# The last output of a two-sequence group: one signal and two stores, or two signals and four stores

## The chip, the cores and the metric

The kernel runs on one core of a Trainium2 chip. The metric is device time in microseconds (us) of one execution. The median of 3 runs of the kernel before is 265.75 us (264.99 to 266.22).

## The reference, cut to what matters

A conditioned sequence layer works on x of 16 sequences x 256 steps x 256 features. A condition vector gives shift, scale and gate for each sequence. First comes a state-space part (normalise, project to 64 complex states, scan over time, project back, gate, add), and then a feed-forward part:

```
y = y + gate_a[:, None] * a_y
y_norm = _ln(y) * (1 + scale_c[:, None]) + shift_c[:, None]
y_mod = y_norm * (1 + scale_ff[:, None]) + shift_ff[:, None]
h = jax.nn.gelu(y_mod @ W1 + b1)          # 256 -> 1024
ff_y = h @ W2 + b2                        # 1024 -> 256
return y + gate_ff[:, None] * ff_y
```

Everything is float32. Each product is made of three matmuls on a high and a low part of both operands.

## The kernel before

The 16 sequences go in NG = 8 groups of SEQ = 2, so one group is 512 columns (2 x 256 steps). Features lie across the 128 partitions, in ND = 2 halves d = 0, 1. The hidden 1024 features are NF = 8 tiles f = 0 to 7.

Each engine runs a list of steps written out by hand; a loop over k holds the steady state, in which the engines work on several groups at once. Semaphores join the lists.

- `f1(g, f)` on TensorE makes hidden tile f of group g in `ps_h`; ScalarE (`gelu`, L795 and L796) turns it into `h` and `hh`; VectorE (`low_h`, L527) makes `hl`, the low part.
- `f2(g, f)` on TensorE adds tile f's share of the second layer into `ps_ff`. Its loop over d issues three matmuls (L973, L974, L975, the helper `split_product`) into `ps_ff[:, 0, :]` and then three into `ps_ff[:, 1, :]`. The last of the six signals `f2_done`.
- `make_out(g)` on VectorE waits for all eight tiles of its group, then runs four instructions (L536), one for each sequence and half of the features: `y = ps_ff * gate + y`. After the two halves of one sequence it signals `out_made`.
- SyncE (the SP queue) first issues the loads, then waits for `out_made` and stores sequence after sequence (L287), both halves of the features in one transfer of 256 KB. It ends with a wait for all stores.
- GpSimd's `add_last_bias` (L330) has added the gated bias to y before, and signals `y1b_made`.

For the last group, g = 7, nothing of a later group is left to be done: after `f2(7, 7)` come only the four VectorE instructions and two stores.

Of the kernel before, what the change touches and what calls it, by code (L numbers as in the profile page):

```python
# [7 lines left out]
ALU = mybir.AluOpType  # L8
# [20 lines left out]
SCALE_A, SHIFT_A, GATE_A, SHIFT_F, SCALE_F, GATE_F, SCALE_C, SHIFT_C = range(0, 16, 2)  # L29


def cond_seq_kernel(nc, pk_in, bt_in, cab_in, wall_in, xr_in, xt_in, w1_in, w2_in, out):


    NB, L, D = 16, 256, 256
    S, F = 64, 1024
    SEQ = 2
    GT = SEQ * L
    NG = NB // SEQ
    NT = GT // P  # L40
    TS = L // P
    ND = D // P
    NF = F // P
# [9 lines left out]
    with ExitStack() as ctx:  # L53
        def sb(name, shape, dt=F32):
            return ctx.enter_context(nc.sbuf_tensor(name, shape, dt))

        def sem(name):
            return ctx.enter_context(nc.semaphore(name))

        ps_h = ctx.enter_context(nc.psum_tensor("ps_h", [P, 2, GT], F32))  # L60
        ps_ff = ctx.enter_context(nc.psum_tensor("ps_ff", [P, ND, GT], F32))
# [20 lines left out]
        mod = sb("mod", [P, NM, NB])  # L82
# [24 lines left out]
        y = sb("y", [P, NG, ND, GT])  # L107
# [34 lines left out]
        stored = sem("stored")  # L142
# [55 lines left out]
        y1b_made = sem("y1b_made")  # L198
# [6 lines left out]
        h_high = sem("h_high")  # L205
        h_low = sem("h_low")
        f2_done = sem("f2_done")
        out_made = sem("out_made")

        HIGH, LOW = slice(0, S), slice(S, P)  # L210
        VEC_CONSTS, POOL_CONSTS, MOD_STEPS, ROT = 9, 3, 6, 4
# [3 lines left out]
        def slot(s):  # L215
            return slice((s % SEQ) * L, (s % SEQ + 1) * L)
# [11 lines left out]
        def y_cols(s, d):  # L228
            return y[:, s // SEQ, d, slot(s)]

        def of(table, t, s):
            return table[:, t, s:s + 1]
# [12 lines left out]
        @block.sync  # L245
        def _(sp):
            def load_rows(k, g, i0, i1):
                if g >= XR:
                    sp.wait_ge(xn_made, TS * SEQ * (g - XR + 1))
                sp.dma_start(xs[:, g % XR, i0 * TS:i1 * TS, :].rearrange("p (s j) d -> p s (j d)", j=TS),  # L250
                             xr_in[SEQ * g + i0:SEQ * g + i1].rearrange("s p c -> p s c")).then_inc(x_loaded[k], 16)

            def load_columns(g):
                sp.dma_start(y[:, g], xt_in[g]).then_inc(xt_loaded[g], 16)

            def load_wall(i, a, b):
                sp.dma_start(wall[:, a:b], wall_in[:, a:b]).then_inc(wall_loaded[i], 16)

            def load_w1(i):
                half = slice(2 * i, 2 * i + 2)  # L260
                sp.dma_start(w1[:, half], w1_in[:, half]).then_inc(w1_loaded[i], 16)

            def load_w2(i):
                half = slice(4 * i, 4 * i + 4)
                sp.dma_start(w2[:, half], w2_in[:, half]).then_inc(w2_loaded[i], 16)

            load_rows(0, 0, 0, 1)
            load_wall(0, SCALE_A, SHIFT_A)
            load_rows(1, 0, 1, 2)
            load_wall(1, SHIFT_A, GATE_A)  # L270
            load_wall(2, GATE_A, SHIFT_F)
            load_w1(0)
            load_rows(2, 1, 0, 2)
            load_columns(0)
            load_wall(3, SHIFT_F, NM)
            load_w1(1)
            load_w2(0)
            load_w2(1)
            load_rows(3, 2, 0, 2)
            load_columns(1)  # L280
            for g in range(2, NG):
                if g + 1 < NG:
                    load_rows(g + 2, g + 1, 0, 2)
                load_columns(g)
            for s in range(NB):
                sp.wait_ge(out_made, s + 1)
                sp.dma_start(out[s // SEQ, :, :, slot(s)], y[:, s // SEQ, :, slot(s)]).then_inc(stored, 16)  # L287
            sp.wait_ge(stored, 16 * NB)

        @block.gpsimd  # L290
        def _(pool):
# [105 lines left out]
        def _(dve):  # L397
# [127 lines left out]
            def low_h(g, f):  # L525
                dve.wait_ge(h_high, NF * g + f + 1)
                dve.tensor_tensor(hl[:, f % HS, :], h[:, f % HS, :], hh[:, f % HS, :].bitcast(F32), ALU.subtract)\  # L527
                   .then_inc(h_low, 1)

            @of_group  # L530
            def make_out(g):
                dve.wait_ge(f2_done, NF * (g + 1))
                for s in (SEQ * g, SEQ * g + 1):
                    dve.wait_ge(y1b_made, s + 1)
                    for d in range(ND):
                        last = dve.scalar_tensor_tensor(out=y_cols(s, d), in0=ps_ff[:, d, slot(s)],  # L536
                                                        scalar=of(mod, GATE_F + d, s), in1=y_cols(s, d), op0=ALU.mult,
                                                        op1=ALU.add)
                    last.then_inc(out_made, 1)

            def low_w1(c):
                dve.wait_ge(w1_high, c + 1)
# [27 lines left out]
            def make_rest():  # L570
# [38 lines left out]
                op1=ALU.add))  # L609
# [5 lines left out]
                op1=ALU.add))  # L615
# [4 lines left out]
                op1=ALU.add))  # L620
# [10 lines left out]
                op0=ALU.mult, op1=ALU.add))  # L631
# [42 lines left out]
                op1=ALU.subtract))  # L674
# [6 lines left out]
                op1=ALU.add))  # L681
# [18 lines left out]
                op1=ALU.add).then_inc(ct_made, 1)  # L700
# [50 lines left out]
            for k in range(3, NG + 3):  # L751
# [12 lines left out]
                low_v(k - 2, 0)  # L764
                low_v(k - 2, 1)
                make_out(k - 3)
                make_y1(k - 1, 0)
                low_h(k - 2, 0)
# [202 lines left out]
        def _(pe):  # L971
            def split_product(dst, wh, wl, ah, al, start, stop):
                pe.matmul(dst, wl, ah, start=start, stop=False)  # L973
                pe.matmul(dst, wh, al, start=False, stop=False)  # L974
                return pe.matmul(dst, wh, ah, start=False, stop=stop)  # L975
# [16 lines left out]
            @of_group  # L992
            def f2(g, f):
                if f == 0 and g >= 1:
                    pe.wait_ge(out_made, SEQ * g)
                pe.wait_ge(h_low, NF * g + f + 1)
                for d in range(ND):
                    cs = slice(d * P, (d + 1) * P)
                    last = split_product(ps_ff[:, d, :], w2h[:, f, cs], w2l[:, f, cs], hh[:, f % HS, :], hl[:, f % HS, :],
                                         f == 0, f == NF - 1)  # L1000
                last.then_inc(f2_done, 1)

            @of_group
            def turn_x(g, i):
# [127 lines left out]
            f1(0, 1)  # L1132
            f1(0, 2)
            f2(0, 0)
            sum_drive(2, 0)
            f1(0, 3)
            f1(0, 4)
            sum_drive(2, 1)
            f2(0, 1)
            f1(0, 5)  # L1140
            f2(0, 2)
            f1(0, 6)
            f2(0, 3)
# [81 lines left out]
```

## Time and profile before

| | |
|---|---|
| median of 3 runs | 265.75 us (264.99, 265.75, 266.22) |
| the profiled execution's own time | 266.57 us |
| its span, first to last instruction | 264.8 us |
| outside the span | 1.8 us |
| TensorE busy | 243.9 us, 92% of the span |
| VectorE, ScalarE, GpSimd busy | 191.3, 180.3, 88.0 us |
| mean granted clock of TensorE | 0.980 |

The span begins with the first instruction and ends with the last one. Every time in the views is counted from its start. The durations below come from the one profiled execution.

### The profile page before, as it was taken

To read this page: it belongs to the slowest core of one execution; us is meant where nothing else is said; L and a number is where in the kernel's file an instruction comes from. 1 tells how busy PE (TensorE), PEld (TensorE's weight loads), DVE (VectorE), ACT (ScalarE), POOL (GpSimd) and SP (SyncE) were. 2 spreads that over 40 slices of the span, in tenths; PEclk is the share of its full clock that TensorE was granted. 3 is DMA by queue.
4 is the path that set the end of the run, shared out by engine and by line. 5 is a ranking of instruction groups with operands and counts; after the bars stand their busy time and mean duration, and the time that the engine had idled before them with its cause. 6 is when DMAs were issued, how large, how long until landed. Compare 5 with 4: busy or idle time off the path is not lost.

```text
span 264.8 us, 3765 instructions
## 1 busy us (share of the span) xinstructions
PE 243.9 (92%) x1220; PEld 207.5 (78%) x1220; DVE 191.3 (72%) x460; ACT 180.3 (68%) x336; POOL 88.0 (33%) x139
## 2 busy tenths in 40 slices
PE   2898823999999999999999999999999999999993
PEld 2898823988888888888888888888888888887882
DVE  4889789796965997599848986798769865235322
ACT  3397168689849794979498857896589835667430
POOL 3629738730180309030911172025408201500000
PEclk9999995799999999999999999999999999999999
DMA  6999700410020001000020002000200020002002
GB/s 211 418 401 399 301 2 1 183 58 1 0 79 2 0 0 53 30 0 1 1 81 0 0 2 79 1 2 1 79 0 2 0 79 0 4 0 79 0 2 79
DMA packets 9299, 17.44 MB, mean 66 GB/s; under 512 B 832, under 2 KB 5056, under 8 KB 9152
## 3 DMA queue, kind: packets, MB, share of 16 engines
q1 hardware_dynamic: 8848, 16.78, 17.0%
q10 hardware_dynamic: 432, 0.43, 0.5%
q8 instruction: 10, 0.16, 0.3%
q14 instruction: 9, 0.07, 0.1%
HBM read 13.01 MB, written 4.19 MB: 65 GB/s over the span
## 4 chain that ended last, share of the span: by engine, by line
PE 86%; DVE 5%; ACT 2%; DMA 2%; issue 2%; POOL 1%; SPq 0%; DVEq 0%; POOLq 0%; ACTq 0%
PE ps_h L973 11%; PE ps_ff L973 11%; PE ps_h L975 11%; PE ps_ff L975 11%; PE ps_h L974 11%; PE ps_ff L974 11%; PE ps_p L1013 4%; PE ps_p L973 3%; PE ps_p L975 3%; PE ps_p L974 3%; PE ps_q L1062 3%; PE ps_q L1052 3%; DMA wall<-in_wall 2%; ACT yn L848 1%; PE ps_h L1069 1%
## 5 line engine op out<-in xcount | busy, mean ns | idle before, releaser
L795 ACT ACTIVATE h<-ps_h,pk 128x512 f32<-128x512 f32 x64 | 44.3, 692 | 49.0 <-PE ps_h L975 42.6
L527 DVE TENSOR_TENSOR hl<-h,hh 128x512 fp32r<-128x512 f32 x64 | 43.9, 687 | 25.0 <-ACT hh L796 24.8
L973 PE MATMUL ps_h<-vh,w1l 128*128 128x512 f32 x128 | 51.6, 403 | 0.0
L973 PE MATMUL ps_ff<-hh,w2l 128*128 128x512 f32 x128 | 51.5, 403 | 0.0
L975 PE MATMUL ps_h<-vh,w1h 128*128 128x512 f32 x128 | 50.2, 392 | 0.0
L975 PE MATMUL ps_ff<-hh,w2h 128*128 128x512 f32 x128 | 50.2, 392 | 0.0
L974 PE MATMUL ps_h<-vl,w1h 128*128 128x512 f32 x128 | 50.0, 390 | 0.0
L974 PE MATMUL ps_ff<-hl,w2h 128*128 128x512 f32 x128 | 49.9, 390 | 0.0
L796 ACT ACTIVATE hh<-ps_h,pk 128x512 fp32r<-128x512 f32 x64 | 43.9, 687 | 0.0
L314 POOL TENSOR_TENSOR var_b<-mv_b,ln_eps 128x4 f32<-128x4 f32 x8 | 1.9, 243 | 81.8 <-DVE mv_b L514 81.8
L975 PEld LDWEIGHTS ps_ff<-hh,w2h 128*128 128x128 f32 x128 | 24.0, 188 | 5.6
L975 PEld LDWEIGHTS ps_h<-vh,w1h 128*128 128x128 f32 x128 | 24.0, 188 | 5.6
L974 PEld LDWEIGHTS ps_ff<-hl,w2h 128*128 128x128 f32 x128 | 24.1, 188 | 4.6
L973 PEld LDWEIGHTS ps_h<-vh,w1l 128*128 128x128 f32 x128 | 24.1, 188 | 4.6 <-ACT hh L796 0.6
L973 PEld LDWEIGHTS ps_ff<-hh,w2l 128*128 128x128 f32 x128 | 24.1, 188 | 4.3
L974 PEld LDWEIGHTS ps_h<-vl,w1h 128*128 128x128 f32 x128 | 24.1, 188 | 4.2
L330 POOL TENSOR_SCALAR y<-y,gate_b 128x256 f32<-128x256 f32 x32 | 22.4, 710 | 0.0
L425 DVE SCALAR_TENSOR_TENSOR ul<-ps_p,mod,uh 128x256 fp32r<-128x256 f32 x32 | 13.9, 477 | 11.6 <-ACT uh L808 11.6
L308 POOL TENSOR_SCALAR xn<-xs,neg_a,rstd_a 128x256 f32<-128x256 f32 x32 | 22.1, 700 | 0.3
L536 DVE SCALAR_TENSOR_TENSOR y<-ps_ff,mod,y 128x256 f32<-128x256 f32 x32 | 13.3, 477 | 9.8 <-PE ps_ff L975 9.8
L295 POOL TENSOR_TENSOR var_a<-mv_a,ln_eps 128x4 f32<-128x4 f32 x8 | 2.5, 316 | 51.0 <-DVE mv_a L417 51.0
L808 ACT ACTIVATE uh<-ps_p,mod 128x256 fp32r<-128x256 f32 x32 | 13.5, 480 | 8.2 <-PE ps_p L1013 8.2
(145 smaller groups left out, 459.4 us busy)
## 6 DMA issues: line engine op xcount, KB each, us to landing
y<-in_xt SPq DMA_DIRECT2D x8, 512.0 KB, 10.6
out_y<-y SPq DMA_DIRECT2D x16, 256.0 KB, 2.5
xs<-in_xr SPq DMA_DIRECT2D x7, 512.0 KB, 12.3
wall<-in_wall SPq DMA_DIRECT2D x1, 1280.0 KB, 10.8
w<-in_w SPq DMA_DIRECT2D x2, 512.0 KB, 9.5
h<-in_w SPq DMA_DIRECT2D x2, 512.0 KB, 13.3
wall<-in_wall SPq DMA_DIRECT2D x3, 256.0 KB, 5.9
xs<-in_xr SPq DMA_DIRECT2D x2, 256.0 KB, 4.3
```

Of the source, the lines that this page charges most:

```text
L308: pool.tensor_scalar(xn[:, t, :], x_rows(s, j), neg_a[:, t:t + 1], rstd_a[:, t:t + 1], ALU.add, ALU.mult).then_inc(xn_made, 1)
L330: last = pool.tensor_scalar(y_cols(s, d), y_cols(s, d), of(gate_b2, d, s), 1.0, ALU.add, ALU.mult)
L425: dve.scalar_tensor_tensor(out=ul[:, d, slot(s)], in0=bank(ps_p, s, d), scalar=of(mod, SCALE_A + d, s), in1=uh[:, d, slot(s)].bitcast(F32) ...
L527: dve.tensor_tensor(hl[:, f % HS, :], h[:, f % HS, :], hh[:, f % HS, :].bitcast(F32), ALU.subtract)\
L536: last = dve.scalar_tensor_tensor(out=y_cols(s, d), in0=ps_ff[:, d, slot(s)], scalar=of(mod, GATE_F + d, s), in1=y_cols(s, d), op0=ALU.mul ...
L795: act.activation(h[:, f % HS, :], ps_h[:, f % 2, :], ACT.Gelu_apprx_tanh, bias=vec(V_B1 + f))
L796: act.activation(hh[:, f % HS, :], ps_h[:, f % 2, :], ACT.Gelu_apprx_tanh, bias=vec(V_B1 + f))\
L808: last = act.activation(uh[:, d, slot(s)], bank(ps_p, s, d), ACT.Copy, scale=of(mod, SCALE_A + d, s))
L973: pe.matmul(dst, wl, ah, start=start, stop=False)
L974: pe.matmul(dst, wh, al, start=False, stop=False)
L975: return pe.matmul(dst, wh, ah, start=False, stop=stop)
L1013: last = pe.transpose(bank(ps_p, s, d)[:, j * P:(j + 1) * P], xn[:, tile_of(i, j), d * P:(d + 1) * P], ident[:, :])
```

## The change

For the last group only:

- `f2(7, 7)` signals after the three matmuls of half d = 0, and again after those of half d = 1, on a semaphore of its own (`last_f2_done`). `f2_done` then ends at 63, and no step waits for more.
- `make_out(7)` goes by halves: it waits for the first signal, makes half 0 of both sequences, waits for the second signal, makes half 1 of both sequences. Each of the four instructions signals `last_out_made`.
- SyncE stores each of the four pieces by itself, 128 KB each.
- For the other groups the order of instructions and signals is that of before.

```diff
-            for s in range(NB):
+            for s in range(NB - SEQ):
                 sp.wait_ge(out_made, s + 1)
                 sp.dma_start(out[s // SEQ, :, :, slot(s)], y[:, s // SEQ, :, slot(s)]).then_inc(stored, 16)
-            sp.wait_ge(stored, 16 * NB)
+            for d in range(ND):
+                for i in range(SEQ):
+                    sp.wait_ge(last_out_made, SEQ * d + i + 1)
+                    sp.dma_start(out[NG - 1, :, d, slot(i)], y[:, NG - 1, d, slot(i)]).then_inc(stored, 16)
+            sp.wait_ge(stored, 16 * (NB + SEQ))
...
+            def add_ff(s, d):
+                return dve.scalar_tensor_tensor(out=y_cols(s, d), in0=ps_ff[:, d, slot(s)], scalar=of(mod, GATE_F + d, s),
+                                                in1=y_cols(s, d), op0=ALU.mult, op1=ALU.add)
+
             @of_group
             def make_out(g):
+                if g == NG - 1:
+                    dve.wait_ge(y1b_made, NB)
+                    for d in range(ND):
+                        dve.wait_ge(last_f2_done, d + 1)
+                        for s in (SEQ * g, SEQ * g + 1):
+                            add_ff(s, d).then_inc(last_out_made, 1)
+                    return
                 dve.wait_ge(f2_done, NF * (g + 1))
...
                     last = split_product(ps_ff[:, d, :], w2h[:, f, cs], w2l[:, f, cs], hh[:, f % HS, :], hl[:, f % HS, :],
                                          f == 0, f == NF - 1)
-                last.then_inc(f2_done, 1)
+                    if g == NG - 1 and f == NF - 1:
+                        last.then_inc(last_f2_done, 1)
+                if g < NG - 1 or f < NF - 1:
+                    last.then_inc(f2_done, 1)
```

The end of SyncE's list before: each of the 16 stores takes 256 rows of 256 numbers.

```order
L254 DMA y<-in_xt 128x1024
L250 DMA xs<-in_xr 128x2x512 [waits xn_made]
L254 DMA y<-in_xt 128x1024 x2
L287 DMA out_y<-y 256x1x256 [waits out_made] x16
L53 UNCONDITIONAL_BRANCH [waits stored]
```

The same place of the changed kernel, whose lines are numbered two or more higher:

```order
L256 DMA y<-in_xt 128x1024
L252 DMA xs<-in_xr 128x2x512 [waits xn_made]
L256 DMA y<-in_xt 128x1024 x2
L289 DMA out_y<-y 256x1x256 [waits out_made] x14
L293 DMA out_y<-y 128x256 [waits last_out_made] x4
L53 UNCONDITIONAL_BRANCH [waits stored]
```

The last two stores have become four of 128 rows of 256 numbers; nothing else of this list has moved.

The end of VectorE's list before, from the last group's eight `low_h` on (`y1b_made` is GpSimd's signal, `f2_done` TensorE's):

```order
L527 TENSOR_TENSOR hl<-h,hh 128x512 [waits h_high] x8
L536 SCALAR_TENSOR_TENSOR y<-ps_ff,mod,y 128x256 [waits y1b_made,f2_done]
L536 SCALAR_TENSOR_TENSOR y<-ps_ff,mod,y 128x256
L536 SCALAR_TENSOR_TENSOR y<-ps_ff,mod,y 128x256 [waits y1b_made]
L536 SCALAR_TENSOR_TENSOR y<-ps_ff,mod,y 128x256
L53 UNCONDITIONAL_BRANCH
```

The same place of the changed kernel:

```order
L533 TENSOR_TENSOR hl<-h,hh 128x512 [waits h_high] x8
L537 SCALAR_TENSOR_TENSOR y<-ps_ff,mod,y 128x256 [waits last_f2_done,y1b_made]
L537 SCALAR_TENSOR_TENSOR y<-ps_ff,mod,y 128x256
L537 SCALAR_TENSOR_TENSOR y<-ps_ff,mod,y 128x256 [waits last_f2_done]
L537 SCALAR_TENSOR_TENSOR y<-ps_ff,mod,y 128x256
L53 UNCONDITIONAL_BRANCH
```

There are four instructions of one shape in both. Before, they go by sequence (half 0, half 1, half 0, half 1) behind one wait for TensorE; now they go by half, and the third has a wait for TensorE of its own. TensorE, ScalarE and GpSimd have the same instructions in the same order in both kernels.

## Rows read from the trace of the kernel before

**Rows 1.** The page's first lines: span, then busy us (share of the span) xinstructions

```profile
span 264.8 us, 3765 instructions
PE 243.9 (92%) x1220; PEld 207.5 (78%) x1220; DVE 191.3 (72%) x460; ACT 180.3 (68%) x336; POOL 88.0 (33%) x139
PE 86%; DVE 5%; ACT 2%; DMA 2%; issue 2%; POOL 1%; SPq 0%; DVEq 0%; POOLq 0%; ACTq 0%
```

**Rows 2.** Timeline of 255 to 266 us: start us, us, engine line op out<-in [idle before]

```profile
256.14 0.69 DVE L527 TENSOR_TENSOR hl<-h,hh 128x512 fp32r<-128x512 f32 x1 [2.13 <-ACT hh L796]
...
259.14 0.39 PE L975 MATMUL ps_ff<-hh,w2h 128*128 128x512 f32 x1
...
259.37 0.39 PE L973 MATMUL ps_ff<-hh,w2l 128*128 128x512 f32 x1
...
259.60 0.39 PE L974 MATMUL ps_ff<-hl,w2h 128*128 128x512 f32 x1
...
259.82 0.40 PE L975 MATMUL ps_ff<-hh,w2h 128*128 128x512 f32 x1
260.26 1.66 DVE L536 SCALAR_TENSOR_TENSOR y<-ps_ff,mod,y 128x256 f32<-128x256 f32 x4 [3.43 <-PE ps_ff L975]
261.17 1.32 SPq L287 DMA_DIRECT2D out_y<-y  x2
```

**Rows 3.** Timeline of 262 to 266 us: the last store's issue alone

```profile
261.95 0.53 SPq L287 DMA_DIRECT2D out_y<-y  x1
```

**Rows 4.** Waits of SyncE's queue: us in total, times, longest us

```profile
SPq L53 <- DMA out_y<-y: 1.9, 1, 1.9
```

**Rows 5.** DMA traffic of 261 to 265 us in 40 slices of 0.1 us

```profile
GB/s 0 0 0 0 0 0 0 0 0 0 0 0 0 82 328 348 369 338 328 328 328 267 359 338 348 338 348 358 318 123 0 0 0 0 0 0 0 0 0 0
DMA packets 544, 0.52 MB, mean 131 GB/s; under 512 B 32, under 2 KB 544, under 8 KB 544
```

**Rows 6.** The stores' line L287, whole span: issue ns min/median/max, and landing

```profile
L287 SPq DMA_DIRECT2D out_y<-y x16: 533/534/613, 76.1 to 261.9; - x16
DMA to landing us min/median/max: 2.4/2.5/2.5
```

**Rows 7.** Timeline of 237.5 to 239.9 us, the same place of group 6

```profile
237.57 0.39 PE L975 MATMUL ps_ff<-hh,w2h 128*128 128x512 f32 x1
...
237.80 0.39 PE L973 MATMUL ps_h<-vh,w1l 128*128 128x512 f32 x1
...
238.00 1.66 DVE L536 SCALAR_TENSOR_TENSOR y<-ps_ff,mod,y 128x256 f32<-128x256 f32 x4 [0.94 <-PE ps_ff L975]
238.03 0.39 PE L974 MATMUL ps_h<-vl,w1h 128*128 128x512 f32 x1
```

**Rows 8.** Line L536 from 215 us on: duration ns min/median/max, first and last start

```profile
L536 DVE SCALAR_TENSOR_TENSOR y<-ps_ff,mod,y x8: 474/475/485, 238.0 to 261.4; 128x256 f32<-128x256 f32 x8
```

**Rows 9.** Line L330, GpSimd's last bias, from 215 us on

```profile
L330 POOL TENSOR_SCALAR y<-y,gate_b x4: 472/480/910, 226.8 to 228.6; 128x256 f32<-128x256 f32 x4
```

**Rows 10.** Timeline of SyncE's queue, 0 to 60 us: other issues

```profile
0.72 0.38 SPq L250 DMA_DIRECT2D xs<-in_xr  x1
1.16 0.42 SPq L257 DMA_DIRECT2D wall<-in_wall  x1
...
8.74 3.28 SPq L254 DMA_DIRECT2D y<-in_xt  x1
12.06 0.45 SPq L250 DMA_DIRECT2D xs<-in_xr  x1
12.55 4.67 SPq L254 DMA_DIRECT2D y<-in_xt  x1
...
26.10 0.38 SPq L250 DMA_DIRECT2D xs<-in_xr  x1
26.52 0.47 SPq L254 DMA_DIRECT2D y<-in_xt  x1
...
48.99 0.94 SPq L254 DMA_DIRECT2D y<-in_xt  x2
```

**Rows 11.** DMA traffic of 0.5 to 2.5 us in 40 slices of 0.05 us

```profile
GB/s 0 0 0 0 0 0 0 0 0 0 0 0 0 0 0 0 0 0 0 0 0 0 0 0 123 205 82 41 82 82 41 82 164 128 0 0 0 179 266 271
```

More of the change, by code:

```diff
@@ L207, in cond_seq_kernel @@
         f2_done = sem("f2_done")
+        last_f2_done = sem("last_f2_done")
         out_made = sem("out_made")
+        last_out_made = sem("last_out_made")
         HIGH, LOW = slice(0, S), slice(S, P)
@@ L534, in make_out @@
                     dve.wait_ge(y1b_made, s + 1)
[L535 to L539, printed above, removed]
+                    add_ff(s, 0)
+                    add_ff(s, 1).then_inc(out_made, 1)
             def low_w1(c):
```

## The prediction

> **What bounds the kernel now.** I read the page first. TensorE is busy for 243.9 of 264.8 us and holds 86% of the chain of work that ended last [rows 1]. The change neither adds, drops nor moves one of its instructions, so up to the last matmul I expect the same times as before. What is left to win or lose lies behind it.
>
> So the second view is the timeline of the last 10 us [rows 2]. The last matmul starts at 259.82 and takes 0.40, so it ends at 260.22; VectorE starts 0.04 later, at 260.26. Its four instructions end at 260.26 + 1.66 = 261.92. One takes 0.475 [rows 8], and as the four take 1.66 they follow each other by (1.66 - 0.48) / 3 = 0.39. The second ends at 260.26 + 0.39 + 0.48 = 261.13 or so, and the first store is issued at 261.17; the fourth ends at 261.92 and the second store is issued at 261.95 [rows 2, 3]. From finished piece to issue it is thus 0.03. An issue takes 0.53 [rows 3, 6]. SyncE then waits 1.9 for the last landing [rows 4]: 261.95 + 0.53 + 1.9 = 264.38, which is 2.43 behind the issue, and between 264.38 and the end of the span at 264.8 lie 0.4.
>
> The third view is the traffic of that stretch [rows 5]. Two stores of 256 KB are 544 packets. The row is empty until slice 13, a quarter full there, and then full, at 328 to 369 GB/s, until slice 29, a third full. So data flows from about 262.38 to 263.94, 1.56 for both, 0.78 for one. That splits a store's 2.43 into 1.2 from issue to first packet (261.17 to 262.38), 0.78 of data, and 0.44 from the last packet to the signal (263.94 to 264.38). The second store's data stands right behind the first's, at 261.95 + 1.2 = 263.15.
>
> The tail that the change can touch is therefore 260.22 to 264.38, 4.2 us of the 264.8.
>
> **The change part by part.**
>
> *The early signal.* Half 0 of `ps_ff` is complete with the matmul that starts at 259.14 and takes 0.39: 259.53 [rows 2]. Before, VectorE waited until 260.22 for it, 0.69 later. Nothing else holds VectorE: its last `low_h` ended at 256.14 + 0.69 = 256.83 [rows 2]. Nor does GpSimd: its last bias instruction started at 228.6 and took at most 0.91 [rows 9], so the wait for all 16 signals instead of 15 costs nothing, with 30 us of cover. What VectorE does while TensorE runs on is seen one group earlier: there the last matmul started at 237.57, VectorE 0.43 later at 238.00, and its four instructions took the same 1.66 beside running matmuls, which kept their distance of 0.23 [rows 7]. So half 0 starts at 259.14 + 0.43 = 259.57, and TensorE loses nothing by an extra signal in mid-stream, as it lost none there. (With a stall of TensorE at the signal, one matmul distance of 0.23 would be lost: one bound.)
>
> *The four VectorE instructions.* Two for half 0: starts 259.57 and 259.96, ends 260.05 and 260.44. The third needs the last matmul, seen at 260.26; but VectorE gets to it only at 260.35 anyway, so the new wait is over before it begins. Starts 260.35 and 260.74, ends 260.83 and 261.22. VectorE is done 0.70 earlier than 261.92. If the satisfied wait cost the overlap of neighbours, the third would start at 260.44 instead of 260.35, 0.09 later: the other bound. But before, the third also had a wait, for `y1b_made`, and kept the step of 0.39. I take 0.
>
> *The issues.* Four now, and they must be counted with their own length, since the pieces come every 0.39. The trace has no store of 128 rows. Nearest by kind are the stores of before, 0.53 [rows 6], with a gap of up to 0.05 between issues 0.58 apart; nearest by number of rows are loads of 128 rows, 0.38 and 0.42 at the start, 0.47 and 2 in 0.94 later, and the shortest distance between two issues is 0.42, from 26.10 to 26.52 [rows 10]. The bounds are so 0.42 and 0.58 from issue to issue; I take 0.48, about that of the plain 128-row loads. The first issue is at 260.05 + 0.03 = 260.08, the last at 260.08 + 3 x 0.48 = 261.52 (bounds 261.34 and 261.82). The last piece, ready at 261.22, waits some 0.3 for SyncE: part of the 0.70 is lost to the two added issues. Before, the last issue was at 261.95; 0.43 is left (bounds 0.61 and 0.13).
>
> *The transfer.* The last store is half as large. If only the data part halves, it lands after 1.2 + 0.39 + 0.44 = 2.03 instead of 2.43. As stores start 0.48 apart and each has 0.39 of data, none queues behind the other. The bounds: 2.43, if the time doesn't fall with size; and 1.83, if the time to the first packet falls as well, to the 1.0 that the first, 128-row load of the kernel shows (issue at 0.72, traffic from slice 24, 1.7 [rows 10, 11]). I take 2.03, since the data part is seen as such in the traffic row.
>
> The Trainium skill, page "DMA: Bandwidth & Descriptors", section "Anatomy of one DMA — SWDGE (gpsimd) path", puts a transfer at a fixed 2.0 us and bytes over 436 GB/s. By that a halved store would save 0.30 instead of 0.40, and the whole sum would be 0.73 instead of 0.83; the trace, with 0.78 for the data of 256 KB, is above the page's 0.60, and the fit is for another path of issue.
>
> *The sum.* Last landing 261.52 + 2.03 = 263.55 instead of 264.38: 0.83 earlier. The 0.4 to the end of the span stays, and so do the 1.8 outside it. Against the profiled execution's own 266.57 that gives 265.7; that execution lay 0.8 above the median of the runs, 265.75, which becomes **264.9 us**. Both bounds together: at worst 261.82 + 2.43 = 264.25, a gain of 0.13; at best 261.34 + 1.83 = 263.17, a gain of 1.2. In shares: 0.3%, between 0.05% and 0.45%. Half a per cent, 1.33 us, is about what a measurement of this kernel can tell from no change, so even the best case stays just below it.
>
> **The rivals.**
>
> *A. The half-size store lands no sooner, or the issues are as long as before* (0.53 each). The saved 0.70 of VectorE goes into SyncE's queue. For it: all 16 stores show one length, 533 to 613 ns [rows 6]. Against it: the loads are shorter [rows 10], and the data part is visibly proportional. Gain 0.1 to 0.55, time 265.2 to 265.65. Chance 0.28.
>
> *B. The tail is faster on VectorE, but SyncE's queue blocks: slower.* Mechanism: an issue takes far longer while many packets are outstanding; two issues took 3.28 and 4.67 at 8.74 and 12.55 [rows 10]. Four stores issued in 1.5 us put 576 packets into the queue (544 before). Against it: those issues had several MB ahead of them, here it is at most 0.5 MB, and the two stores of before went through in 0.53 each. It decides from an issue distance of (264.38 - 2.03 - 260.08) / 3 = 0.76 on; slower by 1.33 needs 1.20. With one issue of 3.28 the last landing is at 260.08 + 2 x 0.48 + 3.28 + 2.03 = 266.35, 2.0 late: 267.7. Chance 0.03.
>
> *C. Each store pays its whole fixed time in line: slower.* With 2.03 for each of four, one behind the other, the last lands at 260.08 + 8.12 = 268.2, 3.8 late: 269.6. Against it: two stores of before were in flight at once, with data without a gap [rows 5]. Chance 0.02.
> The Trainium skill, page "DMA: Bandwidth & Descriptors", section "Measured (HBM→SBUF, 128 partitions, SWDGE, issued from GpSimd)", says to batch transfers to 1 MiB or more, for three quarters of the peak rate, which speaks against cutting 256 KB into 128 KB. Here the traffic of the last two stores ran at 328 to 369 GB/s though each was 256 KB, so the trace doesn't bear the rule out where transfers overlap.
>
> *D. The early signal is not early.* If the signal of half 0 came only when TensorE had run dry, VectorE would start at 260.26 as before, and the order by halves would only move the stores: first issue 260.77, last at 262.21 by issues or 261.95 by VectorE, landing at 264.24, gain 0.1, time 265.6. Against it: group 6, where VectorE started behind its matmul while the next ones ran [rows 7]. Chance 0.05.
>
> *E. More is gained than the rows allow*, over 1.33, because the last wait or what lies outside the span shrinks too. No row speaks for it. Chance 0.04.
>
> The forecast itself, a gain of 0.55 to 1.2, has 0.58.
>
> **How the numbers follow.** The likeliest case gives 264.9. Its bounds give 264.55 to 265.2, rival A reaches to 265.65, and the three runs of before lie 1.2 apart, so that a median may be off by some 0.4 either way. I take 264.2 to 265.9. Forecast and A and D, 0.91 in all, are within 0.5% by their sum; the spread of medians carries about 0.07 of the forecast's past 1.33 and 0.02 of A and D over the other edge. With E that makes faster 0.11, with B and C slower 0.07 (rounded to 0.06, as short stalls stay within), and 0.83 for the same.
>
> **What the changed profile would show.** TensorE's last matmul at 259.8, within the usual scatter. VectorE's four instructions as two pairs or one run that starts 0.43 behind the matmul of half 0, before the last matmul has ended; no idle time before the third over 0.1. Four issues, the first 0.51 behind VectorE's start, 0.42 to 0.58 apart, back to back. The last wait for a landing near 263.55 if the last matmul is where it was, or 3.3 behind the end of the last matmul instead of 4.2. Landing 2.0 instead of 2.4 to 2.5. If landing is still 2.4, or the distance 0.58, it is A; an issue of over 0.8 is B; traffic with gaps and landings further and further behind their issues is C; a VectorE that starts with the last matmul's end is D. The prediction is wrong as well if TensorE's stream up to 259 us changes, which nothing in the change asks for.

## The result, and the profile after

Over 22 runs each, the changed kernel has a median of 265.26 us (263.77 to 266.92) and the kernel before 266.19 us (264.99 to 268.0). The ratio is 0.9963, with a 95% interval of 0.9945 to 0.9981: faster by 0.37%, about 1.0 us (the medians lie 0.93 apart), which is clear of no change but below half a per cent. The forecast was 264.9 with 0.83 us gained. The median of before, first shown as 265.75 from three runs, came out 0.44 higher with 22.

The page's first lines of the changed kernel, to be held against [rows 1] (span; busy us, share and instructions; the chain by engine):

```profile
span 264.1 us, 3767 instructions
PE 244.5 (93%) x1220; PEld 208.1 (79%) x1220; DVE 191.0 (72%) x460; ACT 180.5 (68%) x336; POOL 88.3 (33%) x139
PE 85%; DVE 6%; ACT 2%; POOL 2%; issue 2%; DMA 1%; DVEq 0%; POOLq 0%; ACTq 0%
```

Instruction counts of the compute engines are unchanged, and two transfers came in. The end of the span, in the timeline of the changed kernel (start us, us, engine line op), against [rows 2]:

```profile
259.32 0.39 PE L989 MATMUL ps_ff<-hh,w2h 128*128 128x512 f32 x1
...
259.82 1.66 DVE L537 SCALAR_TENSOR_TENSOR y<-ps_ff,mod,y 128x256 f32<-128x256 f32 x4 [2.80 <-PE ps_ff L989]
260.01 0.39 PE L989 MATMUL ps_ff<-hh,w2h 128*128 128x512 f32 x1
260.33 1.81 SPq L293 DMA_DIRECT2D out_y<-y  x4
```

The wait of SyncE for the last landing, against [rows 4], and the four stores' line (issue ns min/median/max; landing), against [rows 6]:

```profile
SPq L53 <- DMA out_y<-y: 1.5, 1, 1.5
```

```profile
L293 SPq DMA_DIRECT2D out_y<-y x4: 354/438/448, 260.3 to 261.7; - x4
DMA to landing us min/median/max: 1.9/2.0/2.1
```

VectorE now starts before the last matmul has even started (259.82 against 260.01), and its idle time before is 2.80 instead of 3.43. The four issues begin at 260.33, 260.73, 261.21 and 261.69.

Here the last matmul started 0.19 later than before (260.01 against 259.82), which has nothing to do with the change: the first store of the kernel, at 76 us, was already 0.22 later. So I read every trace by its **tail**, from the start of the last matmul to the end of the span. It was 264.78 - 259.82 = 4.96 before, and is 264.06 - 260.01 = 4.05 now: 0.91 shorter. It splits as below. The first line of the table is counted from the matmul that VectorE waits for and is no term of the sum; last issue, landing and end add up to the tail, counted from the start of the last matmul:

| | before | changed | forecast |
|---|---|---|---|
| VectorE starts behind the matmul it waits for | 0.44 | 0.50 | 0.43 |
| last issue | 2.13 | 1.68 | 1.70 |
| issue to landing of the last store | 2.43 | 1.96 | 2.03 |
| landing to end of span | 0.4 | 0.4 | 0.4 |
| tail | 4.96 | 4.05 | 4.13 |

The landing is worked out as in the prediction: 261.69, an issue of 0.45, a wait of 1.5, hence 263.65.

### The profile page after: what moved, and what is told of

It reads as the page before. It is cut to its first block, busy times and chain, and to the rows that moved or that the text cites. A ratio compares the mean times of both kernels' runs of the same rounds, so it can differ in the third digit from the quotient of the medians.

```text
span 264.1 us, 3767 instructions
## 1 busy us (share of the span) xinstructions
PE 244.5 (93%) x1220; PEld 208.1 (79%) x1220; DVE 191.0 (72%) x460; ACT 180.5 (68%) x336; POOL 88.3 (33%) x139
## 4 chain that ended last, share of the span: by engine, by line
PE 85%; DVE 6%; ACT 2%; POOL 2%; issue 2%; DMA 1%; DVEq 0%; POOLq 0%; ACTq 0%
PE ps_h L987 11%; PE ps_h L989 11%; PE ps_ff L987 11%; PE ps_ff L989 11%; PE ps_h L988 11%; PE ps_ff L988 11%; PE ps_p L1030 4%; PE ps_p L987 3%; PE ps_p L989 3%; PE ps_p L988 3%; PE ps_q L1069 3%; PE ps_q L1079 3%; DMA pk<-in_pk 1%; DVE stats_a L418 1%; ACT yn L862 1%
```

## The experiments

Each is told by its difference to the changed kernel; in a diff, `...` stands for lines left out. First come the two kernels run again unedited, which tell what a tail read from one trace is worth. They were the last to be run, so the readings of the others were made before this was known.

**Both kernels again.**

> The kernel before once more, unedited, as a second reading: tail 4.96 within 0.05, ratio 1.000 within its interval. Its interval tells what difference this measurement can see. If the tail came out at 4.7 or less, the readings of the single parts would mean nothing.

> The changed kernel once more, unedited. If the tail read from one trace is a property of the program, it is 4.05 again, within 0.05, while the start of the last matmul may differ by 1 us and more; the ratio to before lies near 0.9963.

The timeline of the kernel before, run again:

```profile
258.12 0.40 PE L975 MATMUL ps_ff<-hh,w2h 128*128 128x512 f32 x1
258.56 1.66 DVE L536 SCALAR_TENSOR_TENSOR y<-ps_ff,mod,y 128x256 f32<-128x256 f32 x4 [3.43 <-PE ps_ff L975]
259.46 1.32 SPq L287 DMA_DIRECT2D out_y<-y  x2
```

The timeline of the changed kernel, run again:

```profile
258.45 1.66 DVE L537 SCALAR_TENSOR_TENSOR y<-ps_ff,mod,y 128x256 f32<-128x256 f32 x4 [2.80 <-PE ps_ff L989]
258.64 0.40 PE L989 MATMUL ps_ff<-hh,w2h 128*128 128x512 f32 x1
258.97 1.82 SPq L293 DMA_DIRECT2D out_y<-y  x4
```

Spans were 263.07 and 262.72, so the tails are 4.95 and 4.08, within 0.03 of the first readings. The last matmul started 1.7 and 1.4 earlier than the first time, and the first store of before at 74.5 instead of 76.1: nearly the whole scatter of a run arises in the first 75 us, in which the weights and rows are loaded. From the first store to the last matmul it is 183.6 to 183.8 us in every trace of this case. The ratios were 0.9989 (0.9968 to 1.001) and 0.9964 (0.9938 to 0.9991). So the times can tell 0.3% with some luck, and the tails about 0.05 us, as far as two readings of each kernel show.

**The early signal alone.** Stores as before, one per sequence.

```diff
-            for d in range(ND):
-                for i in range(SEQ):
-                    sp.wait_ge(last_out_made, SEQ * d + i + 1)
-                    sp.dma_start(out[NG - 1, :, d, slot(i)], y[:, NG - 1, d, slot(i)]).then_inc(stored, 16)
+            for i in range(SEQ):
+                sp.wait_ge(last_out_made, SEQ + i + 1)
+                sp.dma_start(out[NG - 1, :, :, slot(i)], y[:, NG - 1, :, slot(i)]).then_inc(stored, 16)
...
```

> The early signal and the order by halves stay, but the last two stores are those of before, one per sequence, 256 KB each, with both halves. I read every trace by its tail, from the start of the last matmul to the end of the span: 4.96 us before, 4.05 in the changed kernel. Theory (the terms add up: VectorE ends 0.6 earlier, each large store pays its own length): the sequences are complete with the third and the fourth VectorE instruction, 0.39 apart, the second store is issued 0.58 behind the first, lands 2.4 later; tail 4.96 - 0.45 = 4.5, about half of the gain. Rival 1 (the stores alone make the gain, the signal is worth nothing): tail 4.9 to 5.0. Rival 2 (the signal makes it all): tail 4.05 to 4.15.

The timeline, and the wait for the last landing:

```profile
258.80 1.66 DVE L536 SCALAR_TENSOR_TENSOR y<-ps_ff,mod,y 128x256 f32<-128x256 f32 x4 [2.80 <-PE ps_ff L988]
258.99 0.39 PE L988 MATMUL ps_ff<-hh,w2h 128*128 128x512 f32 x1
260.09 1.20 SPq L292 DMA_DIRECT2D out_y<-y  x2
```

```profile
SPq L53 <- DMA out_y<-y: 2.0, 1, 2.0
L292 SPq DMA_DIRECT2D out_y<-y x2: 534/577/620, 260.1 to 260.7; - x2
```

Tail 263.68 - 258.99 = 4.69, a gain of 0.27; ratio 0.9978 (0.9956 to 1.0). The last issue is as early as in the changed kernel (1.68 behind the last matmul), but the store needs 0.62 + 2.0 = 2.6: the two of 256 KB are issued 0.58 apart while each has 0.78 of data, so the second's data stands behind the first's. The last landing bears this out: it comes 3.2 behind the first issue here (1.20 + 2.0) and 3.21 before (261.17 to 264.38), though the second issue follows after 0.58 here and after 0.78 there. I had expected 4.5 and had left that out.

**The four stores alone.** One signal at the end of the last step.

```diff
...
-                    for d in range(ND):
-                        dve.wait_ge(last_f2_done, d + 1)
+                    dve.wait_ge(f2_done, NF * NG)
+                    for d in range(ND):
...
-                    if g == NG - 1 and f == NF - 1:
-                        last.then_inc(last_f2_done, 1)
-                if g < NG - 1 or f < NF - 1:
-                    last.then_inc(f2_done, 1)
+                last.then_inc(f2_done, 1)
```

> Four pieces with four stores, order by halves, but one signal at the end of the last step as before. Theory: VectorE starts 0.43 behind the start of the last matmul; pieces follow by 0.39, issues by 0.40 to 0.48; last issue 0.43 + 0.48 + 0.03 + 1.36 = 2.3 behind the start of the last matmul, landing after 1.96, 0.42 to the end of the span: tail 4.7, a gain of 0.3. Rival 1 (stores alone make the gain): tail 4.05 to 4.2. Rival 2 (the signal makes it all): tail 4.9 to 5.0.

```profile
261.12 0.39 PE L988 MATMUL ps_ff<-hh,w2h 128*128 128x512 f32 x1
261.61 1.66 DVE L536 SCALAR_TENSOR_TENSOR y<-ps_ff,mod,y 128x256 f32<-128x256 f32 x4 [3.49 <-PE ps_ff L988]
262.12 1.81 SPq L292 DMA_DIRECT2D out_y<-y  x4
```

The timeline shows VectorE 0.49 behind the last matmul and the fourth issue at 262.12 + 1.81 - 0.45 = 263.48, 2.36 behind it; that is 0.23 later than the second issue of before. The shorter landing gives back 0.47. Tail 265.85 - 261.12 = 4.73, a gain of 0.23 (0.3 expected); ratio 1.0007 (0.9984 to 1.003), no change that can be seen. Alone, the parts are worth 0.27 and 0.23, together 0.91: the early signal brings the pieces sooner than 256 KB stores can take them, and four stores need the head start to pay for their two added issues.

**Two stores, one per half.** The same bytes as before in 128 rows of 2 KB.

```diff
-                for i in range(SEQ):
-                    sp.wait_ge(last_out_made, SEQ * d + i + 1)
-                    sp.dma_start(out[NG - 1, :, d, slot(i)], y[:, NG - 1, d, slot(i)]).then_inc(stored, 16)
+                sp.wait_ge(last_out_made, SEQ * (d + 1))
+                sp.dma_start(out[NG - 1, :, d, :], y[:, NG - 1, d, :]).then_inc(stored, 16)
...
```

> Early signal and four VectorE instructions as in the changed kernel, but two stores, one per half of the features: 256 KB each, as before, in 128 rows of 2 KB instead of 256 rows of 1 KB. It tells whether a store's time goes by its bytes or by its rows. Last issue as soon as the fourth instruction ends, 1.50 behind the start of the last matmul (1.68 in the changed kernel). If bytes decide, the store lands 2.43 later and the tail is 1.50 + 2.43 + 0.42 = 4.35. If rows decide the part up to the first packet (1.2 with 256 rows, 0.83 with 128), it lands 2.1 later and the tail is 4.0, no longer than with four stores, and the issue takes 0.44 instead of 0.53. Rival (four small ones are what matters): tail over 4.3.

The stores' line, then the traffic of 259.5 to 261 us in slices of 0.0375 us, the first issue being at 259.50:

```profile
L292 SPq DMA_DIRECT2D out_y<-y x2: 350/352/354, 259.5 to 260.3; - x2
DMA to landing us min/median/max: 2.0/2.0/2.1
```

```profile
GB/s 0 0 0 0 0 0 0 0 0 0 0 0 0 0 0 0 0 0 0 0 0 0 218 164 328 492 218 492 382 437 218 601 273 382 437 273 492 328 382 328
```

The first packets come in slice 22, 0.83 behind the issue, against 1.2 for the stores of before, and the issue takes 0.35 instead of 0.53. Tail 262.72 - 258.79 = 3.93, ratio 0.9961 (0.9937 to 0.9985). So cutting into four was not needed: two stores of 128 long rows do at least as well. Against the early signal with the two stores of before (4.69) this is 0.76 less, from two causes of about the same size. Half 0 is complete 0.39 before the first sequence is, so the first issue stands 0.71 behind the last matmul instead of 1.10. And from the first issue to the end of the span it is 3.22 instead of 3.59, 0.37 less, about what the first packet comes sooner.

**Four stores of 256 short rows.** The same bytes and number as in the changed kernel, the other cut.

```diff
-            for d in range(ND):
-                for i in range(SEQ):
-                    sp.wait_ge(last_out_made, SEQ * d + i + 1)
-                    sp.dma_start(out[NG - 1, :, d, slot(i)], y[:, NG - 1, d, slot(i)]).then_inc(stored, 16)
+            for i in range(SEQ):
+                sp.wait_ge(last_out_made, SEQ + i + 1)
+                for q in range(2):
+                    part = slice(i * L + q * P, i * L + (q + 1) * P)
+                    sp.dma_start(out[NG - 1, :, :, part], y[:, NG - 1, :, part]).then_inc(stored, 16)
```

> As the changed kernel, but each of the four stores of 128 KB holds both halves of the features for 128 steps of a sequence: 256 rows of 512 bytes instead of 128 rows of 1 KB. Same bytes, same number of stores, other rows. Theory (rows decide the issue and the way to the first packet): issues of 0.53 for the first and 0.62 for those behind, landing 2.4 to 2.6 as with the stores of before. Rival (bytes decide): issues of 0.35 to 0.45, landing 2.0. The first pair is ready 1.1 behind the start of the last matmul, so by rows the last issue is at 1.1 + 3 x 0.66 = 3.1 and the tail is 5.9; by bytes 1.1 + 3 x 0.48 = 2.5 and 4.9.

The stores' line, and the traffic of 262 to 263.5 us in slices of 0.0375 us, the first issue being at 261.54:

```profile
L294 SPq DMA_DIRECT2D out_y<-y x4: 534/618/622, 261.5 to 263.4; - x4
DMA to landing us min/median/max: 2.1/2.2/2.2
```

```profile
GB/s 0 0 0 0 0 0 0 0 0 0 0 0 0 0 0 0 0 0 0 68 137 232 300 300 341 273 259 273 341 246 287 164 178 82 14 0 0 109 177 232
```

Issues are 0.53 and 0.62, as expected by rows, and the first packets come 262.71 - 261.54 = 1.17 behind the issue, as before. The landing of 2.1 to 2.2 lies between the two expectations: among these stores the issue and the way to the first packet go with the rows, and bytes have a smaller share in the rest. Tail 266.03 - 260.44 = 5.59 (5.9 expected by rows), ratio 1.0051 (1.0024 to 1.0077): the only edit here that is measurably slower than the kernel before, with half of the rows' length and twice their number.

The number of rows alone does not decide it, though. In every store of 256 rows the transfer takes both halves of the features, two separate pieces in each partition of `y`; in every store of 128 rows it takes one. And the kernel before has a load of 256 rows of 2 KB (`128x2x512` in the list of SyncE) that runs with nothing in front of it, whose rows lie side by side in each partition. Its issue, its size, and the traffic of 48.5 to 50.1 us in slices of 0.04 us:

```profile
48.57 0.38 SPq L250 DMA_DIRECT2D xs<-in_xr  x1
xs<-in_xr SPq DMA_DIRECT2D x1, 512.0 KB, 3.6
GB/s 0 0 0 0 0 0 0 0 0 0 0 0 0 0 0 0 0 0 0 0 0 0 0 0 0 0 0 102 154 102 102 205 205 256 205 307 358 358 307 307
```

Its issue takes 0.38, and its first packet comes in slice 27, at 49.58, 1.01 behind: the same as for the load of 128 rows at 0.72 (0.38 and 1.0 [rows 10, 11]). Whether a store of both halves is dear by its rows, by its two separate pieces in each partition or by its direction, no run here separates.

**Eight stores.** Each piece cut into two of 128 rows of 512 bytes.

```diff
                     sp.wait_ge(last_out_made, SEQ * d + i + 1)
-                    sp.dma_start(out[NG - 1, :, d, slot(i)], y[:, NG - 1, d, slot(i)]).then_inc(stored, 16)
+                    for q in range(2):
+                        part = slice(i * L + q * P, i * L + (q + 1) * P)
+                        sp.dma_start(out[NG - 1, :, d, part], y[:, NG - 1, d, part]).then_inc(stored, 16)
...
```

> As the changed kernel, with each piece cut once more: eight stores of 64 KB, 128 rows of 512 bytes. Theory (SyncE's issue distance of 0.48 is what a store costs, the rest overlaps): first issue 0.32 behind the start of the last matmul, the eighth at 0.32 + 7 x 0.48 = 3.7; landing after 1.9 if it goes by rows, 1.75 if by bytes; tail 5.9 to 6.0, so 1.9 us longer than the changed kernel and 1.0 longer than before, 0.4% slower than before. Rival C of the prediction (each store pays its fixed time in line): 8 x 1.9, tail over 12. Rival (issues get shorter with the size): distance 0.3, tail 4.8.

```profile
260.19 0.40 PE L991 MATMUL ps_ff<-hh,w2h 128*128 128x512 f32 x1
260.52 3.68 SPq L295 DMA_DIRECT2D out_y<-y  x8
```

```profile
L295 SPq DMA_DIRECT2D out_y<-y x8: 354/431/434, 260.5 to 263.8; - x8
DMA to landing us min/median/max: 1.6/1.7/1.8
```

Eight issues go through in 3.68, (3.68 - 0.43) / 7 = 0.46 apart, hardly less than the 0.48 of stores twice as large. Tail 265.84 - 260.19 = 5.65, a little below the 5.9 expected; ratio 1.0014 (0.9993 to 1.0036). Neither did the queue block (rival B), nor was a whole store's time paid in line for each (rival C, a tail over 12).

**Two queues.** The pieces of the second sequence are stored from ScalarE's queue.

```diff
             for d in range(ND):
-                for i in range(SEQ):
-                    sp.wait_ge(last_out_made, SEQ * d + i + 1)
-                    sp.dma_start(out[NG - 1, :, d, slot(i)], y[:, NG - 1, d, slot(i)]).then_inc(stored, 16)
+                sp.wait_ge(last_out_made, SEQ * d + 1)
+                sp.dma_start(out[NG - 1, :, d, slot(0)], y[:, NG - 1, d, slot(0)]).then_inc(stored, 16)
...
+            for d in range(ND):
+                act.wait_ge(last_out_made, SEQ * d + 2)
+                act.dma_start(out[NG - 1, :, d, slot(1)], y[:, NG - 1, d, slot(1)]).then_inc(stored, 16)
```

> As the changed kernel, but the pieces of the second sequence are stored from ScalarE's queue, those of the first from SyncE's. In the changed kernel the last issue began 0.18 behind the end of its piece, since SyncE needs 0.40 to 0.48 from issue to issue. Theory (SyncE's issues bind): the last issue starts 0.03 behind its piece, tail 4.05 - 0.18 = 3.9. Rival (VectorE or the transfers bind): tail 4.0 to 4.1; and if issues from two queues hinder each other, each longer than 0.45, tail over 4.1.

```profile
258.80 0.39 PE L991 MATMUL ps_ff<-hh,w2h 128*128 128x512 f32 x1
259.12 1.13 SPq L292 DMA_DIRECT2D out_y<-y  x2
259.52 1.13 ACTq L984 DMA_DIRECT2D out_y<-y  x2
```

The landing of ScalarE's two stores:

```profile
DMA to landing us min/median/max: 1.9/1.9/1.9
```

Every issue takes 0.35 now, none stands behind another, and the last one starts at 259.52 + 1.13 - 0.35 = 260.30, 1.50 behind the last matmul instead of 1.68. Tail 262.59 - 258.80 = 3.79 (3.9 expected), 0.26 less than in the changed kernel, ratio 0.9958 (0.9929 to 0.9988). The 0.18 is shown; some 0.08 more comes from a landing of 1.9 instead of 2.0, probably because the landing is counted from the start of an issue that is itself 0.10 shorter (0.35 instead of 0.45). The Trainium skill, page "DMA: Bandwidth & Descriptors", section "Issuing engines are not separate DMA queues", says that issuing from several engines saves only the time that the issues take. The trace agrees as far as it goes: 0.18 of the 0.26 is the wait behind another issue, and the rest has the size of the shorter issue.

**The two waits swapped.**

```diff
-                    dve.wait_ge(y1b_made, NB)
                     for d in range(ND):
                         dve.wait_ge(last_f2_done, d + 1)
+                        dve.wait_ge(y1b_made, NB)
```

> As the changed kernel, with VectorE's two waits ahead of the last output in the other order: first the signal of TensorE, then that of GpSimd, as it stood in the kernel before. VectorE began 0.44 behind the start of the matmul that it waits for before, but 0.50 in the changed kernel, 0.50 with the early signal and old stores, and 0.49 with the late signal and four stores: all of these have GpSimd's wait first. Theory (the order of the two waits costs 0.06): VectorE starts 0.44 behind, tail 4.05 to 4.0. Rival (the cause is the early signal's place or its new semaphore): 0.50 again.

```profile
259.15 0.39 PE L989 MATMUL ps_ff<-hh,w2h 128*128 128x512 f32 x1
...
259.58 1.66 DVE L537 SCALAR_TENSOR_TENSOR y<-ps_ff,mod,y 128x256 f32<-128x256 f32 x4 [2.73 <-PE ps_ff L989]
```

VectorE starts 0.43 behind its matmul again, and the tail is 263.82 - 259.84 = 3.98, 0.07 less. The order of the waits is the cause. What it does is seen in the chain of work that ended last, first of the changed kernel, then of the swapped one (start us, us, what):

```profile
259.73 0.03 issue
259.75 0.02 DVEq L545
259.77 0.04 issue
259.82 0.88 DVE y L537 x2
```

```profile
259.55 0.03 issue
259.58 0.04 DVE y L537
```

With TensorE's wait written second, that wait (L545) is a step of its own for VectorE's sequencer: 0.02, and 0.04 more until the instruction starts. With TensorE's wait written first, the instruction itself starts 0.03 after the signal. The ratio, 0.9975 (0.9953 to 0.9998), cannot tell so little.

**Half 0 first.** For the last two tiles TensorE makes both shares of half 0, then both of half 1.

```diff
+                if g == NG - 1 and f >= NF - 2:
+                    if f == NF - 1:
+                        pe.wait_ge(h_low, NF * NG)
+                        for d in range(ND):
+                            cs = slice(d * P, (d + 1) * P)
+                            for e in (NF - 2, NF - 1):
+                                last = split_product(ps_ff[:, d, :], w2h[:, e, cs], w2l[:, e, cs], hh[:, e % HS, :],
+                                                     hl[:, e % HS, :], False, e == NF - 1)
+                            last.then_inc(last_f2_done, 1)
+                    return
...
```

> As the changed kernel, with the last two steps of the second layer in the order tile 6 half 0, tile 7 half 0, tile 6 half 1, tile 7 half 1, so that half 0 is complete six matmuls before the end instead of three. Theory (the first pieces no longer stand in front of the last ones, on VectorE 0.1 and on SyncE 0.18): half 0 starts 0.69 earlier, the third instruction starts 0.50 behind the start of the last matmul, the last issue 0.50 + 0.39 + 0.48 + 0.03 = 1.40 to 1.45 behind it instead of 1.68; tail 3.8. TensorE loses nothing, as tile 7's low part lay ready 1.6 before it was needed. Rival (TensorE now waits for tile 7): an idle stretch in its row before the last 12 matmuls, up to 0.3, and no gain in time; rival (VectorE's end is set by the last matmul alone): tail 4.0 or more.

```profile
258.42 0.88 DVE L537 SCALAR_TENSOR_TENSOR y<-ps_ff,mod,y 128x256 f32<-128x256 f32 x2 [2.12 <-PE ps_ff L989]
258.93 2.12 SPq L293 DMA_DIRECT2D out_y<-y  x4
259.29 0.40 PE L989 MATMUL ps_ff<-hh,w2h 128*128 128x512 f32 x1
259.73 0.88 DVE L537 SCALAR_TENSOR_TENSOR y<-ps_ff,mod,y 128x256 f32<-128x256 f32 x2 [0.43 <-PE ps_ff L989]
```

VectorE's four are two pairs now, the second 0.44 behind the last matmul. TensorE does not wait: tile 7's low part is ready at 256.30, the first of the twelve matmuls starts at 256.77, and all keep their distance of 0.23. The margin is thus 0.47, less than the 1.6 that I had named. Tail 262.97 - 259.29 = 3.68 (3.8 expected), ratio 0.996 (0.9935 to 0.9985).

**All of it together.** Half 0 first and as one store, the waits swapped, half 1 as two stores from two queues.

```diff
...
+            sp.wait_ge(last_out_made, SEQ)
+            sp.dma_start(out[NG - 1, :, 0, :], y[:, NG - 1, 0, :]).then_inc(stored, 16)
+            sp.wait_ge(last_out_made, SEQ + 1)
+            sp.dma_start(out[NG - 1, :, 1, slot(0)], y[:, NG - 1, 1, slot(0)]).then_inc(stored, 16)
...
+            act.wait_ge(last_out_made, 2 * SEQ)
+            act.dma_start(out[NG - 1, :, 1, slot(1)], y[:, NG - 1, 1, slot(1)]).then_inc(stored, 16)
```

> The early half 0 of the run before (tile 6 and 7 of half 0, then of half 1), the two waits of VectorE in the old order, half 0 as one store of 256 KB in 128 rows, and half 1 as two stores of 128 KB, the first from SyncE's queue, the last from ScalarE's. With the early half alone the tail was 3.68, and its last issue stood 0.03 behind its piece. Theory (nothing but the two last VectorE instructions, one issue and one landing is left behind the last matmul): 0.44 + 0.39 + 0.48 + 0.03 + 1.9 + 0.42 = 3.66, no more than 0.03 below the early half alone. Rival (the issues and landings in front of the last one still delay it): tail down to 3.5.

```profile
258.28 0.40 PE L991 MATMUL ps_ff<-hh,w2h 128*128 128x512 f32 x1
258.71 0.88 DVE L537 SCALAR_TENSOR_TENSOR y<-ps_ff,mod,y 128x256 f32<-128x256 f32 x2 [0.50 <-PE ps_ff L991]
259.22 0.35 SPq L293 DMA_DIRECT2D out_y<-y  x1
259.62 0.35 ACTq L984 DMA_DIRECT2D out_y<-y  x1
```

Tail 261.91 - 258.28 = 3.63, the shortest of all (3.66 expected), 0.42 to 0.45 below the changed kernel but only 0.05 below half 0 first alone, where two readings of one kernel differed by 0.03; median 265.22 (263.7 to 266.23), ratio 0.9962 (0.9942 to 0.9982). By the times it can't be told from the changed kernel run beside it (0.9964).

## Why the prediction was right

The direction and the size came out: 0.83 us forecast, 0.91 in the tail, about 1.0 by the ratio. The median itself lies 0.36 above the forecast of 264.9 because that of before came out 0.44 higher with more runs. By its steps, one of which came out by luck:

- *TensorE unchanged.* Right; its last matmul differs only by what a run's first 75 us leave behind.
- *The early signal, 0.43 behind its matmul.* Off by 0.07: 0.50, from the order of the two waits. The prediction said that GpSimd's wait "costs nothing" since its signal had long come, and did not look at what its place does to TensorE's wait. The swapped order gave 0.43.
- *Four instructions in one run, the third's new wait free.* Right: 1.66, as before.
- *The issues.* I took 0.48 from issue to issue and a last issue 1.70 behind the last matmul; it was 0.40, 0.48, 0.48 and 1.68. The first distance is shorter because the first issue stands alone (0.35), those right behind another take 0.43 to 0.45. The lower bound of 0.42 was said to be of 128-row loads, but the load issued at 26.10 has 256 rows; the sum does not change by it. That SyncE's queue eats part of VectorE's 0.70 is shown by the two queues.
- *The landing.* 2.03 forecast, 1.96 measured, but the mechanism was wrong, and the number came out by luck. I halved the data part by bytes and took the way to the first packet as fixed at 1.2, with 1.0 as its bound. It was 0.83 with 128 rows, below my bound, and the remainder shrank from 1.23 only to 1.13, where I had 0.83. With the bytes of before and 128 rows the store lands in 2.0 to 2.1; with half the bytes and 256 rows in 2.1 to 2.2. The two errors, 0.37 too long and 0.30 too short, nearly cancelled. The same sum on the two-store version would have failed: 4.35 by bytes, 3.93 measured. By the Trainium skill, page "DMA: Bandwidth & Descriptors", section "Anatomy of one DMA — SWDGE (gpsimd) path", a fixed 2.0 us and bytes over 436 GB/s, the estimate for the step from 128 to 256 KB is 0.30; it is for another path of issue, and at 128 rows the traces here show about 0.1.
- *The rivals.* A did not happen: the issues were 0.35 to 0.45 and the landing fell by 0.47. But its doubt about size was nearly right, as halving the bytes at 128 rows is worth only about 0.1. B and C are excluded by issues 0.40 to 0.48 apart and by eight stores that kept 0.46; D by VectorE's start before the last matmul; E by a tail that is 0.91 shorter, not 1.33.

## What to carry to other kernels

Read a change at the end of a kernel from the last instruction that it doesn't touch: the tail repeated to 0.03 us where whole runs scatter by 3 us. Cut the last output along the order in which its parts become complete, and store each part as it does; among the stores here those of 128 long rows were issued and landed sooner than those of 256. A cut that only makes more transfers is paid for by 0.35 to 0.45 us of issue each. The early signal and the four stores need each other: 0.27 and 0.23 apart, 0.91 together. Two stores, one per half, do for the second as well as four.

## What was not expected of the hardware

- The length of a store's issue and the time to its first packet went with the number of rows, not with the bytes: 0.35 and 0.83 us with 128 rows (at 512 bytes and at 2 KB the issue is the same), 0.53 and 1.17 to 1.2 us with 256 rows (512 bytes and 1 KB). A load of 256 rows had 0.38 and 1.01, so it is not the number of rows alone. A store's issue right behind another took 0.08 to 0.10 longer (0.43 to 0.45, and 0.62).
- Among stores of 128 rows, 64, 128 and 256 KB landed after 1.6 to 1.8, 1.9 to 2.1 and 2.0 to 2.1 us.
- Two waits ahead of a VectorE instruction cost 0.07 more with the long-satisfied one first: the other is then a step of its own, seen as L545 in the chain.
